# Tail of the attention stage and start of the expert stage of a gated block, written as straight lists per engine

## The diff under test

Each operation of a step becomes a small function of its tile (`do_...`), with the waits it had. Steps 0 to 5 are written out as lists, steps 6 to 17 stay a loop over `body(t)` in the same order. Steps 18 to 29 and the first sixteen chunks of the first group become one straight list per engine in a new order. Some functions get further waits there. Two of the eight low parts of the expert weights are made behind chunks 17 and 21, the other six at other places of VectorE's list, and `b_rstd` of tile 14 moves from ScalarE to GpSimd beside that of tile 15. The residual biases (`keep_bias`) go to the end of GpSimd's list. Cut to its core:

```diff
@@ gpsimd
...
+            def deviate(tile):
+
+                done(pool, "b_normed", tile)
+                done(pool, "b_moments", tile + 1)
+                pool.tensor_tensor(b_ln[:, 0:1], b_mv[:, 1:2], eps2[:, 0:1], ALU.add).then_inc(s["b_log_var"], 1)
+                done(pool, "b_log_var", tile + 1)
+                pool.tensor_tensor(b_ln[:, 1:2], b_ln[:, 0:1], eps2[:, 3:4], ALU.pow).then_inc(s["b_rstd"], 1)
...
+            for t in range(6, 18):
                 body(t)
+
...
+            do_b_shifted(14)
+            do_b_probs(14)
+            do_q_scaled(15)
+            do_b_shifted(15)
+            do_g_done(11)
+            do_h_high(13)
+            do_b_probs(15)
+            deviate(14)
+            do_h_low(13)
+            do_h_high(14)
+            deviate(15)
+            do_h_low(14)
+            do_g_shifted(15)
+            group_done(pool, "g_shifted", TILES)
+            pool.tensor_tensor(flat(b_ge), eps2[:, 4:5].to_broadcast([P, E * PER]), flat(b_ge), ALU.pow).then_inc(s["g_exped"], 1)
+            do_h_high(15)
+            do_g_done(15)
+            keep_bias(0)
+            keep_bias(1)
+            keep_bias(2)
+            do_h_low(15)
             keep_bias(3)
@@ scalar
...
+            do_b_attended(14)
+            do_b_exped(15)
+            act.preload_act_table_set("gelu_apprx_tanh_and_others")
+            gelu(0, 0)
+            do_v_copied(15)
+            gelu(0, 1)
+            do_b_probs_copied(15)
+            do_b_scaled(14)
+            gelu(0, 2)
+            do_b_attended(15)
+            gelu(0, 3)
+            round_act(0, 1)
+            round_act(0, 3)
+            gelu(0, 4)
+            do_b_scaled(15)
+            gelu(0, 5)
+            do_g_copied(11)
+            gelu(0, 6)
+            gelu(0, 7)
+            round_act(0, 5)
+            gelu(0, 8)
             round_act(0, 7)
-
-            for k in range(8, NK):
+            gelu(0, 9)
+            gelu(0, 10)
+            gelu(0, 11)
+            round_act(0, 9)
+            gelu(0, 12)
+            round_act(0, 11)
+            gelu(0, 13)
+            round_act(0, 13)
+            gelu(0, 14)
+            gelu(0, 15)
+            round_act(0, 15)
+            for k in range(16, NK):
...
@@ vector
...
+            def do_b_maxed(i):
+
+                b_log = ps_s[:, :, :].rearrange("p a (c k) -> p (a c) k", k=S)
+                if i > 10:
+                    done(dve, "b_probs_turned", i)
+                done(dve, "b_scored", i + 1)
+                dve.tensor_tensor(b_sh[:, :, :], b_log, causal.unsqueeze(1).to_broadcast([P, 2 * C, S]),
+                                  ALU.add).then_inc(s["b_causal"], 1)
+                done(dve, "b_causal", i + 1)
+                dve.tensor_reduce(b_mx[:, :], b_sh[:, :, :], AX_X, ALU.max).then_inc(s["b_maxed"], 1)
...
+            do_q_sumsq(14)
+            do_q_normed(14)
+            do_b_maxed(13)
+            do_x1_made(15)
+            do_a_moments(15)
+            do_k_sumsq(14)
+            do_g_biased(11)
+            low(w2_lo, w2_whole, w2_hi, quarter(0), w2_high, 1, w2_low)
+            do_k_normed(14)
+            do_g_maxed(11)
+            do_b_summed(13)
+            do_b_stats(12)
+            do_b_moments(12)
+            do_b_sum_inv(13)
+            do_b_normed(12)
+            do_q_sumsq(15)
+            do_b_maxed(14)
+            do_q_normed(15)
+            low(w1_lo, w1_whole, w1_hi, quarter(0), w1_high, 1, w1_low)
+            do_b_summed(14)
+            do_g_biased(12)
+            do_b_sum_inv(14)
+            do_k_sumsq(15)
+            do_g_summed(11)
+            do_k_normed(15)
+            do_b_stats(13)
+            do_b_moments(13)
+            do_b_normed(13)
+            do_b_maxed(15)
+            do_g_sum_inv(11)
+            do_g_biased(13)
+            low(w2_lo, w2_whole, w2_hi, quarter(1), w2_high, 2, w2_low)
+            do_b_summed(15)
+            do_b_sum_inv(15)
+            low(w1_lo, w1_whole, w1_hi, quarter(1), w1_high, 2, w1_low)
+            do_b_stats(14)
+            do_b_moments(14)
+            do_b_normed(14)
+            round_dve(0, 0, True)
+            rest(0, 0)
+            do_g_biased(14)
+            low(w1_lo, w1_whole, w1_hi, quarter(2), w1_high, 3, w1_low)
+            do_b_stats(15)
+            do_b_moments(15)
+            do_b_normed(15)
+            round_dve(0, 2, True)
+            rest(0, 1)
+            do_g_biased(15)
+            rest(0, 2)
+            rest(0, 3)
+            round_dve(0, 4, True)
+            rest(0, 4)
+            round_dve(0, 6, True)
+            rest(0, 5)
+            rest(0, 6)
+            rest(0, 7)
+            do_g_maxed(15)
+            round_dve(0, 8, True)
+            rest(0, 8)
+            weigh(0, 0, True)
+            low(w2_lo, w2_whole, w2_hi, quarter(2), w2_high, 3, w2_low)
+            rest(0, 9)
+            round_dve(0, 10, True)
+            round_dve(0, 12, True)
+            weigh(0, 1, True)
+            rest(0, 10)
+            rest(0, 11)
+            rest(0, 12)
+            round_dve(0, 14, True)
+            rest(0, 13)
+            accumulate(0, 1, True)
+            rest(0, 14)
+            weigh(0, 2, True)
+            rest(0, 15)
+            group_done(dve, "g_exped", TILES)
+            dve.tensor_reduce(b_gs[:, :], b_ge[:, :, :].rearrange("p e c -> p c e"), AX_X, ALU.add).then_inc(s["g_summed"], 1)
+            group_done(dve, "g_summed", TILES)
+            dve.reciprocal(b_gr[:, :], b_gs[:, :]).then_inc(s["g_sum_inv"], 1)
...
-                    if k == 12 and first:
-                        group_done(dve, "g_exped", TILES)
-                        dve.tensor_reduce(b_gs[:, :], b_ge[:, :, :].rearrange("p e c -> p c e"), AX_X, ALU.add).then_inc(s["g_summed"], 1)
-                        group_done(dve, "g_summed", TILES)
-                        dve.reciprocal(b_gr[:, :], b_gs[:, :]).then_inc(s["g_sum_inv"], 1)
+                    if first and k == 17:
+                        low(w1_lo, w1_whole, w1_hi, quarter(3), w1_high, 4, w1_low)
+                    if first and k == 21:
+                        low(w2_lo, w2_whole, w2_hi, quarter(3), w2_high, 4, w2_low)
...
@@ tensor
...
+            def do_b_weighted(i):
+
+                done(pe, "x_masked", i + 5)
+                done(pe, "b_causal", i + 2)
+                if i > 10:
+                    done(pe, "b_probs_copied", i + 1)
+                    done(pe, "v_copied", i + 1)
...
+            def do_b_out(i):
+
+                done(pe, "g_biased", i)
+                done(pe, "b_attended", i + 1)
+                if 10 < i < 13:
+                    done(pe, "a_scaled", i + 4)
...
+            def do_b_probs_turned(i):
+
+                if i > 14:
+                    done(pe, "v_copied", i + 1)
+                done(pe, "k_copied", i + 2)
+                done(pe, "b_probs", i + 1)
+                transposes(lambda c: b_pn[:, 2 * c:2 * c + 2, :].rearrange("p b k -> p (b k)")).then_inc(s["b_probs_turned"], 1)
...
+            do_g_projected(10)
+            do_x_out(14)
+            do_k_projected(13)
+            do_b_weighted(11)
+            do_v_projected(12)
+            do_a_turned(14)
+            do_q_turned(13)
+            do_b_out(11)
+            do_k_turned(13)
+            do_q_projected(14)
+            do_b_probs_turned(12)
+            do_b_turned(11)
+            do_b_scored(13)
+            do_x_probs_turned(15)
+            do_x_weighted(15)
+            do_k_projected(14)
+            do_x_out(15)
+            do_v_projected(13)
+            do_g_projected(11)
+            do_b_weighted(12)
+            do_q_turned(14)
+            done(pe, "g_biased", 12)
+            do_a_turned(15)
+            do_b_out(12)
+            do_k_turned(14)
+            do_q_projected(15)
+            do_b_scored(14)
+            do_b_turned(12)
+            do_b_probs_turned(13)
+            do_v_projected(14)
+            do_g_projected(12)
+            done(pe, "q_normed", 16)
+            do_q_turned(15)
+            do_k_projected(15)
+            do_b_weighted(13)
+            do_b_out(13)
+            do_k_turned(15)
+            do_b_scored(15)
+            do_b_probs_turned(14)
+            do_g_turned(7)
+            do_b_turned(13)
+            do_b_weighted(14)
+            do_g_projected(13)
+            do_v_projected(15)
+            hidden(0, 0)
+            hidden(0, 1)
+            do_b_out(14)
+            do_b_probs_turned(15)
+            hidden(0, 2)
+            do_b_turned(14)
+            do_b_weighted(15)
+            do_g_projected(14)
+            hidden(0, 3)
+            do_b_out(15)
+            hidden(0, 4)
+            hidden(0, 5)
+            hidden(0, 6)
+            do_b_turned(15)
+            hidden(0, 7)
+            do_g_projected(15)
+            second(0, 0, True)
+            do_g_turned(11)
+            second(0, 1, True)
+            hidden(0, 8)
             second(0, 2, True)
             second(0, 3, True)
```

(324 more changed lines are left out.)

852 lines of the change are left out of this document (428 added, 424 removed).

## The program it belongs to

```python
x = x + tanh(g_xattn) * xattn(layernorm(x), ctx, mask)      # cross attention
h = layernorm(layernorm(x))                                  # second norm with ln_g, ln_b
q, k, v = h @ Wq, h @ Wk, h @ Wv                             # heads of 64
q, k = l2norm(q) * q_scale, l2norm(k) * k_scale
attn = softmax(causal(10 * q @ k.T))
out = (attn @ v) @ Wo
h = layernorm(out)
gate = softmax(h @ gate_w + gate_b)                          # over 8 experts
hid = gelu(einsum('bsd,edf->bsef', h, w1) + b1)
exp_out = einsum('bsef,efd->bsed', hid, w2) + b2
x = x + tanh(g_ffn) * layernorm(sum_e(gate_e * exp_out_e))
```

## The kernel as it stood

| what | value |
|---|---|
| time, median of 3 runs | 512.11 us (511.43 to 514.59) |
| the profiled execution | 511.68 us, span 509.9 us |
| TensorE matmul busy | 454.0 us (89%) |
| VectorE busy | 411.0 us (81%) |
| ScalarE busy | 367.3 us (72%) |
| GpSimd busy | 272.8 us (53%) |
| chain that ended last | TensorE 53%, GpSimd 15%, ScalarE 13%, VectorE 13% |

### Its profile

How to read it: one execution, slowest core, us unless ns; L and a number is a source line. 1 busy time by engine, 2 the same in 40 slices (tenths; PEclk the granted TensorE clock), 3 DMA queues, 4 the chain that set the end, 5 groups by cost and what they waited for, 6 DMA issues and landing times.

```text
span 509.9 us, 12541 instructions
## 1 busy us (share of the span) xinstructions
PE 454.0 (89%) x4807; PEld 371.6 (73%) x4807; DVE 411.0 (81%) x711; ACT 367.3 (72%) x658; POOL 272.8 (53%) x273
## 2 busy tenths in 40 slices
PE   3467879999999999999988776899999999999995
PEld 2245657788887888888876665688888888888884
DVE  0727888888899888888888766688889988988996
ACT  2626798888888888788876564666767776776764
POOL 4587798789989999899988654440000000000000
PEclk9868999999999999999999998999999999999999
DMA  4593000000000000000000000050200500230030
GB/s 94 188 304 73 5 17 18 17 3 17 17 19 12 8 17 18 3 3 3 1 3 3 2 3 1 4 164 1 104 3 0 187 0 0 58 127 0 0 82 21
DMA packets 24616, 20.38 MB, mean 40 GB/s; under 512 B 6923, under 2 KB 19014, under 8 KB 24566
## 3 DMA queue, kind: packets, MB, share of 16 engines
q1 hardware_dynamic: 24150, 19.48, 13.0%
q0 software_dynamic: 128, 0.20, 0.3%
q10 hardware_dynamic: 288, 0.00, 0.0%
HBM read 18.56 MB, written 1.11 MB: 39 GB/s over the span
## 4 chain that ended last, share of the span: by engine, by line
PE 53%; POOL 15%; ACT 13%; DVE 13%; issue 3%; SPq 2%; DMA 0%; DVEq 0%; POOLq 0%; ACTq 0%
PE ps_q L984 7%; PE ps_q L986 7%; PE ps_q L985 7%; POOL b_sh L460 5%; PE ps_t L1034 5%; PE ps_y L1120 5%; DVE b_mx L789 4%; DVE b_sh L786 3%; DVE a_ss L781 3%; PE ps_t L984 3%; PE ps_t L986 3%; PE ps_s L984 3%; PE ps_t L985 3%; PE ps_s L986 3%; PE ps_s L985 3%
## 5 line engine op out<-in xcount | busy, mean ns | idle before, releaser
L740 DVE TENSOR_TENSOR hid_lo<-hid,hid_hi 128x512 fp32r<-128x512 f32 x128 | 87.9, 691 | 17.1 <-ACT hid_hi L539 14.8
L512 POOL TENSOR_TENSOR y_v<-y_mv,eps 128x4 f32<-128x4 f32 x3 | 0.6, 201 | 128.0 <-DVE y_mv L908 128.0
L548 ACT ACTIVATE hid<-ps_s,cols 128x512 f32<-128x512 f32 x62 | 42.7, 689 | 23.2 <-PE ps_s L986 23.0
L548 ACT ACTIVATE hid<-ps_t,cols 128x512 f32<-128x512 f32 x62 | 42.6, 688 | 20.2 <-PE ps_t L986 20.2
L984 PE MATMUL ps_q<-hid_hi,w_hi 128*128 128x512 f32 x128 | 50.7, 396 | 0.1
L986 PE MATMUL ps_q<-hid_hi,w_lo 128*128 128x512 f32 x128 | 50.7, 396 | 0.0
L985 PE MATMUL ps_q<-hid_lo,w_hi 128*128 128x512 f32 x128 | 50.5, 395 | 0.0
L460 POOL TENSOR_TENSOR b_sh<-b_sh,b_mx 128x1024 f32<-128x1024 f32 x16 | 30.5, 1906 | 26.3 <-DVE b_mx L789 26.3
L539 ACT CAST hid_hi<-hid 128x512 fp32r<-128x512 f32 x64 | 39.8, 622 | 6.0 <-ACT hid L548 0.7
L1120 PE MATMUL ps_y<-wo_s,b_aT 128*128 128x128 f32 x256 | 33.3, 285 | 6.8 <-ACT b_aT L686 6.1
L1120 PEld LDWEIGHTS ps_y<-wo_s,b_aT 128*128 128x128 f32 x256 | 31.2, 199 | 8.7 <-issue 7.5
(11 more groups left out here) (217 smaller groups left out, 1408.3 us busy)
## 6 DMA issues: line engine op xcount, KB each, us to landing
gate_rows<-gates_dram SPq DMA_DIRECT2D x32, 256.0 KB, 5.0
w_whole<-in_L_ffn_w_dram SPq DMA_DIRECT2D x8, 512.0 KB, 6.8
x_in<-in_x_dram SPq DMA_DIRECT2D x16, 64.0 KB, 2.0
c_in<-in_ctx_dram SPq DMA_DIRECT2D x16, 64.0 KB, 2.0
m_in<-in_mask_BxSxS_if_dram SPq DMA_DIRECT2D x32, 32.0 KB, 2.1
out_dram<-y_all SPq DMA_DIRECT2D x3, 256.0 KB, 2.5
wqkv_whole<-in_L_ffn_Wq_dram SPq DMA_DIRECT2D x1, 512.0 KB, 3.9
wqkv_whole<-in_L_ffn_Wk_dram SPq DMA_DIRECT2D x1, 512.0 KB, 4.5
```

Source lines behind the costliest of these rows:

```text
L548: act.activation(hid[:, k % RING, :], hid_bank(g, k), ACT.Gelu_apprx_tanh, bias=cols[:, ROW_B1 + k:ROW_B1 + k + 1]).then_inc(hid_done, 1)
L740: dve.tensor_tensor(hid_lo[:, k % RING, :], hid[:, k % RING, :], hid_hi[:, k % RING, :].bitcast(F32), ALU.subtract).then_inc(lo_done, 1)
```

## Measured

About level: a run takes 0.39% more time than it did.

The changed kernel took 514.78 us (median of 20 runs, 513.21 to 516.1) against 512.12 us before (20 runs, 511.43 to 515.04). The ratio is 1.0039, with an interval of 1.0024 to 1.0054: slower by 0.4%, small but clear of zero. The profiled execution took 516.01 us, with a span of 514.2 us. The spans of the two traces differ by more than the times do: runs of one kernel scatter by some 2 us, which by the traces arise in the first 55 us, where both kernels do the same work in the same order.

What follows compares the result with a forecast made beforehand. The prediction took TensorE time lost between about 259 us and the even mixture, about 12.4 us, as what could be won. Two thirds, 8 us, gave 512.1 - 8 = 504 us, range 498.5 to 510.5.

Steps and rivals of the forecast that it cites:

- The two low parts fall where VectorE has some slack.: In the expert mixture: two of eight low parts of expert weights moved there fit VectorE's slack; no work is removed.
- Two thirds of 12.4 us, 8 us.: From about 259 us until the mixture runs evenly: 8 us of about 12.4 us lost TensorE time is won.
- the projections of queries and keys would come earlier: In the last attention steps: TensorE's new list issues these projections, which take turns in ps_q, earlier; no size of its own.
- the four windows of the sum: Before the even mixture: TensorE idled 10.72 us in four 10 us windows, plus about 1.7 us of clock, about 12.4 us.
- the 1.94 us wait: Key projection of tile 15: waited 1.94 us for VectorE, which is given low parts of expert weights among the norms.
- In-order VectorE stalls at the first weighing for gate rows, 517 us.: At the first weighing, ahead of other low parts: TensorE stops as often as before, 5 us added, 517; chance 0.08 slower.

## Looking back

### Why the prediction was wrong

The forecast was 504 us, faster by 8 us; measured were 514.78 us, 0.4% slower. The main cause is a part of the change to which the forecast gave no price: GpSimd's adds of the residual bias for the first three groups of tokens, moved from the attention steps to the end of GpSimd's list. They now run inside the expert mixture, at 345.19 us, and hold up VectorE there, next to a low part of the expert weights that the change put at the same place. Eight chunks of the mixture took 16.23 us instead of 11.10. With the adds alone moved back into earlier idle time of GpSimd, at 303.42 us, the same chunks took 11.54 us, and the kernel 509.16 us, faster than before by 0.5 to 1.0%. The forecast missed by about as much in its main term, the 8 us that the new order was to win: it won 2.99 us.

**What held up VectorE.** In these traces each add of GpSimd lengthens the VectorE operation beside it that has both inputs in SBUF by about 1.1 us. The accumulation took 1.79 us instead of 0.68, the subtraction for the low half 1.77 instead of 0.69, the low part 2.30 instead of 1.22: three times about 1.1 us more. GpSimd's three adds took 5.21 us there, against 3.72 us where VectorE had little of that kind beside them, so both engines were slowed. The Trainium skill states in "SBUF — State Buffer", section "Who interferes with whom", that a VectorE instruction with two SBUF inputs contends with a GpSimd instruction that reads SBUF. The traces agree, by the lengths just given.

**"The two low parts fall where VectorE has some slack."** Taken alone this was right: with the adds moved back and the low parts still behind chunks 17 and 21, the eight chunks lost 0.44 us, though the two low parts take 2 x 1.22 = 2.44 us. The step that failed is that the adds, put at nothing, were not reckoned against the same slack. VectorE was busy 10.56 of 11.10 us in these chunks before. With the adds there and all low parts made earlier the loss was 2.08 us, with both 5.13 us. So 5.13 - 2.08 - 0.44 = 2.61 us arise only when they meet. It is not that GpSimd holds up more: from the accumulation on, its work there lengthened VectorE's operations by about 4.5 us in both kernels (1.11 + 1.08 + 1.08 + 0.25 + 0.95 us with the low part among them, 1.10 + 1.09 + 1.09 + 1.24 us without). By an estimate, about 1.1 of the 2.61 us is TensorE standing still for longer, since the slack that takes up most of the low parts can be used only once, and about 1.5 us is TensorE's clock. TensorE stood still for 2.84 us, then its granted clock was 0.71 on average from 355 to 360 us, so partly at the lower of its two levels, 1.2 GHz:

```profile
355.00:360.00 5.00, 5.00 (x17) 3.97 (x17) 4.43 (x9) 2.16 (x4) 0.00 (x0) 0.71 0.00 0
```

Over the eight chunks the clock was 0.89, and 0.11 of 13.20 us busy is 1.45 us. In the kernels that had the adds or the low parts alone in the mixture it stayed at 1.00. That split of the 2.61 us is worked out from the traces; no run took the clock by itself.

**"Two thirds of 12.4 us, 8 us."** The direction of this term was right and its size was not. With both parts out of the mixture, the new order took 2.99 us less than before from the cross-attention weighting of tile 14 to the end of the 32nd chunk (108.76 instead of 111.75 us), and the kernel was faster by 0.54% (0.31 to 0.77%). The step that failed is that the projections of queries and keys would come earlier. They take turns in one buffer; the last three starts, 8.69 and 7.55 us apart before, were 9.59 and 8.88 us apart after, and the last one came 35.81 us after that weighting instead of 34.53. The longest waits of TensorE up to the first hidden chunk changed their names: VectorE's normed queries for the key projection (1.94 us) before, ScalarE's copies out of the buffer of the transposes and values (2.5 us in two waits for the copied values alone) after. That part became 1.08 us longer, 50.45 against 49.37 us. All that was won lies behind it, where hidden chunks fill the tail of the last two tiles: 4.06 us, 31.84 against 35.90 us. (The idle time ahead of the four windows of the sum, which the forecast put at no more than 1.6 us in 10 us, was up to 1.68 us; the sum does not use it.)

The forecast linked the 1.94 us wait to the low parts in VectorE's list, and the trace of before does not bear that out. The normed queries, which free the buffer, stood behind two softmax operations of the tile before (mask and maximum), and the low part came after them. VectorE before, then after:

```profile
289.33 1.22 DVE L786 TENSOR_TENSOR b_sh<-ps_s,cst 128x1024 f32<-128x1024 f32 x1
290.58 1.22 DVE L789 TENSOR_REDUCE b_mx<-b_sh 128x16 f32<-128x1024 f32 x1
291.71 1.21 DVE L797 TENSOR_TENSOR a_qk<-ps_q,a_r 128x1024 f32<-128x1024 f32 x1
292.85 2.02 DVE L723 TENSOR_TENSOR w_lo<-w_whole,w_hi 128x1024 fp32r<-128x1024 f32 x1
```

```profile
291.64 1.23 DVE L1100 TENSOR_TENSOR b_sh<-ps_s,cst 128x1024 f32<-128x1024 f32 x1 [0.18 <-PE ps_t L1531]
292.90 1.22 DVE L1103 TENSOR_REDUCE b_mx<-b_sh 128x16 f32<-128x1024 f32 x1
294.04 1.22 DVE L1113 TENSOR_TENSOR a_qk<-ps_q,a_r 128x1024 f32<-128x1024 f32 x1
295.17 2.02 DVE L1026 TENSOR_TENSOR w_lo<-w_whole,w_hi 128x1024 fp32r<-128x1024 f32 x1
```

The new order keeps both ahead of the normed queries. The last key projection then started 1.13 us after they were done (0.06 us before), so TensorE's own list and its wait for ScalarE were what held it last. This is read from the two traces alone; no run changed it.

**"In-order VectorE stalls at the first weighing for gate rows, 517 us."** The time on the slow side was near by luck, the mechanism was not it: the first weighing waited for nothing at 334.47 us. VectorE did stop TensorE, but some 16 us later, at subtractions held up by GpSimd.

### What to carry to other kernels

An operation moved off the critical path to "the end of the list" of an idle engine is not free: look at what runs beside it there. For VectorE and GpSimd, compare how long operations of one shape take while the other engine works and while it idles. The trace of before already had the price: its low parts of 128 x 1024 took up to 2.82 us beside GpSimd's work and 1.22 us where GpSimd idled:

```profile
307.46 2.82 DVE L723 TENSOR_TENSOR w_lo<-w_whole,w_hi 128x1024 fp32r<-128x1024 f32 x1
...
320.65 1.22 DVE L723 TENSOR_TENSOR w_lo<-w_whole,w_hi 128x1024 fp32r<-128x1024 f32 x1
```

Sum up all that a change puts into one stretch of a nearly full engine: two parts that cost 2.08 and 0.44 us alone cost 5.13 us together. And when idle time in a pipeline is to be won by reordering, see for each long wait which operation ended it and what stood ahead of that one, and whether the new order moves it.

### What the runs showed of the hardware

Not all of VectorE's work was held up by GpSimd. The weighing, which reads one large input from PSUM, took 0.74 us amid four adds of GpSimd when the old order had the adds and low parts late, as it did elsewhere, while two subtractions just ahead of it took 3.36 us instead of about 1.3. The rounding cast of 128 x 512, with a single input, was held up as well: in the changed kernel without the late low parts it took 1.51 us beside the adds instead of 0.42. And in the changed kernel a stop of TensorE of 2.84 us was followed by some 3 us in which its matmuls stood 0.43 us apart instead of 0.23.
